# Extra TensorE matmuls of constant tiles at stage boundaries of an eight-stage transformer kernel

**Profile.** One profiled execution on the slowest core, in us unless ns is written; L12 is line 12 of the kernel. 1 busy time (PEld: TensorE's weight loads), 2 busy tenths in 40 slices (PEclk: granted clock), 3 DMA queues, 4 the chain that ended last, 5 costly groups with the idle time before them and its releaser, 6 DMA issues. The chain is left out here.

```text
span 1869.9 us, 45870 instructions
## 1 busy us (share of the span) xinstructions
PE 1708.4 (91%) x17153; PEld 1123.4 (60%) x17168; DVE 1122.8 (60%) x2430; ACT 857.7 (46%) x2143; POOL 615.1 (33%) x1050
## 2 busy tenths in 40 slices
PE   4999969899999999858979999979999989996897
PEld 2555554587787777656665555546777745553443
DVE  5677667566666666553276766652232256777886
ACT  3555426455555555525445344434343345443332
POOL 4466409222323223300013565400000035664350
PEclk9999959999999999959999999979999999998998
DMA  4000050000000000010010000000000010000001
GB/s 112 2 3 3 2 145 5 9 7 8 4 7 7 4 7 5 1 45 23 23 40 12 3 3 3 3 1 1 1 0 0 0 46 2 3 2 2 1 0 45
DMA packets 47715, 27.49 MB, mean 15 GB/s; under 512 B 10928, under 2 KB 44464, under 8 KB 47536
## 3 DMA queue, kind: packets, MB, share of 16 engines
q1 hardware_dynamic: 42800, 24.64, 4.7%
q10 hardware_dynamic: 4736, 0.35, 0.2%
HBM read 22.88 MB, written 2.10 MB: 13 GB/s over the span
## 5 line engine op out<-in xcount | busy, mean ns | idle before, releaser
L771 DVE TENSOR_REDUCE neg_max<-scores 128x8 f32<-128x1024 f32 x192 | 235.0, 1224 | 133.5 <-PE scores L560 48.9
L1777 POOL TENSOR_TENSOR probs<-probs,inverse 128x512 f32<-128x512 f32 x128 | 133.3, 1041 | 329.9 <-DVE inverse L1978 329.9
L528 PE MATMUL scores<-k_diag,q_all 32*128 32x512 f32 x768 | 216.0, 639 | 0.9 <-DVE dropped L2112 0.9
L542 PE MATMUL turned<-q_diag,k_all 32*128 32x512 f32 x768 | 216.4, 638 | 0.0
L706 ACT ACTIVATE probs<-turned 128x1024 f32<-128x1024 f32 x128 | 131.1, 1024 | 176.5 <-PE turned L574 176.5
L412 POOL TENSOR_TENSOR k_diag<-k_all,hmask 128x512 f32<-128x512 f32 x96 | 100.0, 1043 | 325.8 <-ACT k_all L681 290.5
L1912 ACT ACTIVATE probs<-scores,neg_max 128x128 f32<-128x128 f32 x512 | 180.7, 386 | 5.3 <-DVE neg_max L1970 5.3
L1478 ACT ACTIVATE hidden_f<-hb_f,b_f 128x512 f32<-128x512 f32 x128 | 88.0, 687 | 129.4 <-PE hb_f L1425 129.2
L1434 PEld LDWEIGHTS yb_f<-w_f,hidden_f 128*128 128x128 f32 x1024 | 119.2, 192 | 14.8 <-issue 14.8
L1434 PE MATMUL yb_f<-w_f,hidden_f 128*128 128x128 f32 x1024 | 119.3, 275 | 0.0
L1425 PE MATMUL hb_f<-xn_all_f,w_f 128*128 (+1 forms) x256 | 117.3, 602 | 0.0
(11 more groups left out here) (306 smaller groups left out, 3646.0 us busy)
## 6 DMA issues: line engine op xcount, KB each, us to landing
ctx_t<-in_ctx_t_dram SPq DMA_DIRECT2D x24, 256.0 KB, 3.2
w_f<-in_L_ffn_W_dram SPq DMA_DIRECT2D x16, 256.0 KB, 3.2
x_state<-in_x_dram SPq DMA_DIRECT2D x4, 512.0 KB, 8.4
ctx_t<-in_ctx_t_dram SPq DMA_DIRECT2D x16, 128.0 KB, 2.1
out_dram<-x_state SPq DMA_DIRECT2D x4, 512.0 KB, 5.4
w_f<-in_L_ffn_We_dram SPq DMA_DIRECT2D x1, 1024.0 KB, 6.6
taps_f<-in_L_ffn_conv_w_dram SPq DMA_DIRECT2D x1, 768.0 KB, 6.8
w_e_f<-_ffn_expert_weights_dram SPq DMA_DIRECT2D x1, 512.0 KB, 4.4
```

What stands on the lines that cost most here:

```text
L528: last = nc.tensor.matmul(scores[pair][:, (g % 2) * 512:(g % 2 + 1) * 512], cols(q_all, b, S)[quad_rows(g), :], k_diag[quad_rows(g), b % 2 ...
L542: nc.tensor.matmul(turned[:, (g % 2) * 512:(g % 2 + 1) * 512], cols(k_all, b, S)[quad_rows(g), :], q_diag[quad_rows(g), b % 2, :, :].rearr ...
L771: v.tensor_reduce(neg_max[:, b % 2, 8 * pair:8 * pair + 8], scores[pair][:, :].rearrange("p (h k) -> p h k", k=S), axis=X_AXIS, op=ALU.max ...
L1777: nc.gpsimd.tensor_tensor(p4, p4, inverse[:, n % 2, CH * h:CH * h + CH].unsqueeze(2).to_broadcast([P, CH, S]), ALU.mult).then_inc(s["prob_ ...
```

**Timings so far.**

- median of 3 runs: 1874.23 us (1871.02 to 1875.43)
- the profiled execution's own time: 1871.81 us
- its span: 1869.9 us
- mean granted TensorE clock: 0.955
- busy: TensorE, VectorE, ScalarE, GpSimd: 91%, 60%, 46%, 33%
- granted clock in 40 slices of 46.7 us, tenths: 9999959999999999959999999979999999998998

**Task.**

```python
for layer in range(4):
    x = x + tanh(g_xattn[layer]) * attention[layer](layernorm(x), ctx)
    x = x + tanh(g_ffn[layer]) * ffn[layer](layernorm(x))
# ffn[0]: 8 linear experts of 128x128, the best 2 by a router
# ffn[1]: 8 experts of 128x512x128 (ReLU), best 2, at most 20 tokens of a sequence each
# ffn[2]: 4 experts of 128x512x128 (GELU), best 2, behind a two-layer router
# ffn[3]: quantised linear map, convolution over 3 tokens, SiLU, quantised linear map
```

**Patch.** A helper issues n matmuls of two constant tiles (128x128 by 128x512, bf16) into a PSUM bank that holds nothing needed at that point. It is called ten times, 184 matmuls in all, three times of them behind a wait that stood there or was added for it. Nothing reads their results.

```diff
+def keep_clock(nc, st, bank, n):
+    for _ in range(n):
+        nc.tensor.matmul(bank, st.identb[:, :], st.own_rows[:, 0:4, :].rearrange("p b k -> p (b k)"), start=True, stop=True)
 # linear_experts, TensorE
+            keep_clock(nc, st, bank[7][:, :], 10)
             feed.tensor(pe, 0, 0, 0)
...
+            keep_clock(nc, st, bank[7][:, :], 44)
             pe.wait_ge(weights_done, 1)
             for p in range(NP):
                 experts(p, p % 2)
+            pe.wait_ge(summed[0], 4 * (NP - 1))
+            keep_clock(nc, st, bank[4][:, :], 16)
 # capacity_experts, TensorE
+            keep_clock(nc, st, bank[0][:, :], 10)
             ahead(pe, lambda p, r: feed.tensor(pe, p, r, 0), logits_of, NP)
+            keep_clock(nc, st, bank[0][:, :], 24)
             pe.wait_ge(count_done, 1)
             nc.tensor.matmul(bank[5][:, 0:NB * E], st.tri[:, :], router.chosen[:, :], start=True, stop=True) \
                 .then_inc(count_done, 1)
+            keep_clock(nc, st, bank[0][:, :], 14)
...
             ahead(pe, rows, scatter_back, NP)
+            pe.wait_ge(row_copied, 2 * NP)
+            keep_clock(nc, st, bank[0][:, :], 12)
 # gelu_experts, TensorE
+            keep_clock(nc, st, hb[0][:, :], 10)
             pairs(pe, lambda p, r, half: feed.tensor(pe, p, r, 0), NP)
...
             block_of(NBLK - 1, True)
+            keep_clock(nc, st, hb[0][:, :], 20)
 # quantised_conv, TensorE
+            keep_clock(nc, st, y_ps[0][:, 0:512], 16)
             pe.wait_ge(const, 1)
 # attention_wide, TensorE
             pe.wait_ge(st.loads["wide"].sem, st.loads["wide"].total)
+            keep_clock(nc, st, y_ps[:, :], 8)
```

**Outcome.** About level: a run takes 0.29% less time than it did.

| | before | after |
|---|---|---|
| median | 1873.24 us (6 runs) | 1865.96 us (6 runs, 1864.32 to 1875.07) |
| ratio after to before | | 0.9971, 95% interval 0.9959 to 0.9984 |
| the profiled execution's span | 1869.9 us | 1862.4 us |
| mean granted TensorE clock | 0.955 | 0.974 |

The kernel is faster by 5 to 7 us: 5.4 by the ratio, 7.3 by the medians. The forecast was 16. (The helper is called eleven times, not ten as the description of the change has it; the sum of 184 matmuls is right.) By the mean clock and the span, the clock was low for 2 x 0.045 x 1869.9 = 168 us before and 2 x 0.026 x 1862.4 = 97 us after. So 71 us of low clock went, for 7 us of time. The profiled execution is the fastest of the six.

A forecast was written before the change was run, and what follows sets the result against it. Where the change acts, TensorE was taken to bound the kernel only because its clock is low. The terms 9 + 3 + 2 + 1.5 + 3 - 2.4 came to 16 us, for 1858 us, between 1850 and 1868.

The forecast's parts named there:

- the two feeds with router products: Linear and capacity stages' feeds: 6 us off each, less about 1.5 us of filler delay each, leaving 9 us.
- The step that failed: Linear and capacity feeds: at clock 1.0 after the head matmuls, about 0.75 us a pair for 16 pairs.
- Its price of a pair: Linear stage's feed: about 0.75 us a pair at 1.0, set by the loop through VectorE and ScalarE, against 1.14.
- The linear experts: Start of the linear stage's experts: 44 fillers fit the gap before them and save half of 4 us, 2 us.
- The third and fourth attention: Starts of these two attention stages: faster by about 1.5 us each, 3 us in the sum.
- The stage ends: Capacity and GELU stage ends: 12 fillers end 1.4 us late, 20 cost about 1 us; 2.4 us lost.
- The wide attention: Start of the wide attention: its first 3 us at half clock give 1.5 us.
- The GELU stage: GELU stage's lighter feed and the router products behind it: should give 3 us.
- The convolution's fillers: Convolution: sixteen fillers come long before its first transpose and do nothing.
- The strongest way to a slower kernel: Whole kernel: fillers do not raise the clock and only add time, 1886 us; chance 0.04 of slower by over 0.2%.

**Why the forecast gain was more than twice the measured one.**

The forecast was 1858 us, and the kernel took 1866 instead of 1873: inside the stated range, with a gain of 5 to 7 us where 16 was forecast. The main cause is that the granted clock fell again inside the two feeds with router products, where the forecast had it up to the end: they gave 4.3 us instead of 9. The direction was right, and so was the mechanism in its first half: fillers raise the granted clock, and what TensorE does next gets shorter (a pair of sequences 0.73 us at 1.0 and 1.17 us at 0.50). That it is the clock is shown by a kernel with the same 184 fillers cut from 512 to 8 columns: its mean clock was 0.951 and its ratio to the kernel before 1.0010 (1.0000 to 1.0019).

**The step that failed: that ten matmuls at the head of a feed keep the clock up through it.** The prediction took this for granted for all 16 pairs of two feeds, the linear and the capacity stage's, and counted 9 us for it; no row that it read shows such a feed at full clock. Its price of a pair was right: 0.75 us forecast, 0.73 measured, but only for the first half of the linear feed. The clock fell to 0.50 at 242.1 us, 6 us into the feed, while TensorE's row says busy without a gap, and from there a pair took 1.17 us again. In the capacity stage it fell 2.5 us into the feed, which there begins 1.2 us after the last head filler. The ten fillers delayed the start of the linear feed by 0.6 us and that of the capacity feed by nothing, where 1.5 us each was forecast. The two feeds ended 3.1 and 1.2 us sooner in their stages, 4.3 in all. The feed's own work, transposes of 128 columns and router products of 8, did not hold the clock. The Trainium skill's page "TensorE: Matmul & The Clock Gate" says in Part 1 that low is the default state and that activity lifts it, which this trace bears out (0.50 before the feed's fillers, 1.0 behind them). Its section "HAM oscillation — how this bites in real kernels" traces the falls of its example to waits for data. Here the only idle time in TensorE's row between the start of the linear feed and the fall was 0.26 us, so no such wait stands ahead of this one.

This was tested. With one more wide filler behind every pair, and 16 instead of 10 at the head of the capacity stage, the clock stayed at 1.0 through both feeds in the profiled execution, and the feeds took 13.9 and 14.2 us instead of 15.7 and 18.4. They ended 4.4 and 5.3 us sooner in their stages than before the change, 9.7 us in all, where the forecast had 9. The kernel took 1859.7 us, ratio 0.9933 (0.9919 to 0.9946) against 0.9971 (0.9959 to 0.9984) for the change. That is 6 us by the medians, most of the 8 that were missing, and 4.6 us in the two stages of the profiled execution. With ten at the head of the capacity stage, one filler a pair was not enough in every execution: in the profiled one the clock fell 2 us into the capacity feed, stayed down, and the fillers cost 0.35 us a pair; the runs spread over 1857 to 1872 us.

**The linear experts: 2 us forecast, 0.3 found.** The 44 fillers ahead of the experts took 11.8 us, about as forecast, but then TensorE stood idle for 2.1 us and the clock fell again at about 266 us, 0.7 us into the experts, for 3.4 us. Before the change it was low for the experts' first 4 us, so that stretch stayed nearly as long, and their matmuls took 56.9 us against 57.2. With 54 fillers, which reach up to the experts, they took 55.2 us.

**The third and fourth attention: 3 us forecast, 0.1 found.** The fourth became shorter by 1.6 us, the third longer by 1.5 us: its clock fell at 965.7 us and was low until 972.6, for 5.8 us of TensorE's work instead of 3.9 us before. The 12 fillers ahead of it did not carry over the idle time between them and its first matmul at 966.7 us. And the fourth attention's 1.6 us were luck: over the six profiled executions with the same 20 wide fillers ahead of it, it took 210.4 us in two, with the clock up at its start, and 212.0 to 213.3 us in four, in which the clock fell 2 to 4 us after its start. Before the change it took 212.0.

**The stage ends: 2.4 us of cost forecast, 2.8 found.** The wait for the next stage grew from 0.9 to 2.5 us behind the capacity stage and from 0.9 to 2.0 us behind the GELU stage. Without the 12 fillers of the capacity stage it was 0.9 us again, and the third attention did not become longer (254.0 us against 255.0).

**Near the mark.** The wide attention gained 1.5 us as forecast; how much of this is due to the 16 fillers at the end of the linear stage and how much to the 8 at its own start was not tested. What follows the feed in the capacity stage, which the forecast left out, gained 0.9 us before the tail. The GELU stage gained 2 us before its tail against 3 forecast; its feed, too, had its clock fall at 1229 us, halfway. The convolution's fillers changed nothing, as forecast (145.3 and 145.2 us). The strongest way to a slower kernel, that the clock would not rise, did not come: it rose 3.1 us after the first filler of the linear stage.

**What to carry to other kernels.**

A raised clock is a state that the next work must keep up by itself: before counting a stretch at full clock, look for a stretch of the same kind of work in the trace that stays there, since busy time alone does not tell. Fillers pay where TensorE is the bound and they reach right up to its work or stand inside it; in front of an idle gap of 2.1 us they gave 0.3 us. At the end of a stage they lengthen it where TensorE is the last to finish (by 1.6 us behind the capacity stage and 1.2 behind the GELU stage), and did not behind the linear stage, where VectorE's wait for the next stage was 0.85 us with 16 fillers and without. Count the gain by TensorE-bound time at half clock, and not by all low time: here 71 us less of low clock were worth 7 us. And compare several executions before a gain of 1 or 2 us in one stage is put down to a change.

**What was not expected of the hardware.**

The granted clock fell while TensorE's busy time was 3.00 of 3.00 us, with 25 matmul instructions in it, on a feed of 128-column transposes and 8-column products. That row counts modelled ends, so short waits may hide in it. An estimate: work that takes 1.17 us a pair at half clock would take 0.59 at full clock, and the pairs took 0.73. The clock stayed at 1.0 in the same feed with one 512-column bf16 matmul added to each pair, whose pairs took 0.80 to 0.84 us. Whether that is due to the width of the added matmul or to the waits that it fills was not tested. But once low, the same mixture did not lift it: in one execution it was at 0.50 from 805 to 829 us with TensorE's row busy throughout, until the 24 fillers behind the feed came.

Where in a stage the clock falls differs between executions of the same code (242.1 and 240.1 us in the linear stage, 2.5 and 6.6 us into the capacity feed), and with it a stage's length (95.4 and 97.0 us; 167.3 and 165.4). Why it falls at one point rather than another was not tested.
